# Attention kernel: value products of two key blocks issued as one run, behind the second block's score products

## What was changed

In the loop over key blocks of a head, `weigh` is no longer called for every block. It is called twice in a row in every odd block, for the two blocks before. `turn_out` of the head before moves from block 1 to block 2.

```diff
                 for kb in range(KB):
                     scores(g, m, kb, 1)
-                    if kb > 0:
+                    if kb == 1 and not first:
+                        weigh(g - 1, m - 1, KB - 1)
+                    if kb % 2 == 1:
+                        if kb > 1:
+                            weigh(g, m, kb - 2)
                         weigh(g, m, kb - 1)
-                    elif not first:
-                        weigh(g - 1, m - 1, KB - 1)
                     if kb + 1 < KB:
                         scores(g, m, kb + 1, 0)
                     elif not last:
                         scores(g + 1, m + 1, 0, 0)
-                    if kb == 1 and not first:
+                    if kb == 2 and not first:
                         turn_out(g - 1, m - 1)
```

## The program it belongs to

```python
B, T, d = x.shape            # 2, 2048, 256
h = N_HEADS                  # 16
dh = d // h                  # 16
...
q = proj_h(v @ Wq.T)
k = proj_h(v @ Wk.T)
vv = jnp.transpose((v @ Wv.T).reshape(B, T, h, dh), (0, 2, 1, 3))
sc = (-jnp.einsum('bhqi,bhki->bhqk', q[..., :1], k[..., :1]) + jnp.einsum('bhqc,bhkc->bhqk', q[..., 1:], k[..., 1:])) / dh ** 0.5
at = jax.nn.softmax(sc, axis=-1)
out = jnp.einsum('bhqk,bhkc->bhqc', at, vv)
```

## Baseline

| | |
|---|---|
| median time (3 runs) | 1552.13 us (1550.77 to 1554.75) |
| span of the profiled execution | 1552.1 us |
| PE busy | 1417.7 us (91%) |
| ACT busy | 1174.6 us (76%) |
| DVE busy | 808.3 us (52%) |
| exponential, ACT L531 | 1024 instructions, 1021 ns for one |
| window 800 to 1000 us | PE busy 196.90 us, ACT busy 169.55 us, granted clock 0.99 |

### One profiled run, no edit

How to read it: one execution, slowest core, us unless ns; L and a number is a source line. 1 busy time by engine, 2 the same in 40 slices (tenths; PEclk the granted TensorE clock), 3 DMA queues, 4 the chain that set the end, 5 groups by cost and what they waited for, 6 DMA issues and landing times.

```text
span 1552.1 us, 23791 instructions
## 1 busy us (share of the span) xinstructions
PE 1417.7 (91%) x7776; PEld 464.6 (30%) x7776; DVE 808.3 (52%) x1538; ACT 1174.6 (76%) x1390; POOL 121.2 (8%) x136
## 2 busy tenths in 40 slices
PE   2885879999999999999999999999999999987885
PEld 1442312222222222222222222222222222435564
DVE  5885844444434444434444434444444444468988
ACT  3463378888878888878888878888888888666473
POOL 1232300000000000000000000000000001112103
PEclk9988989999999999999999999999999999998998
DMA  4333310000000000000000000000000000000003
GB/s 158 79 82 103 79 45 21 22 22 29 27 26 19 25 23 21 21 22 22 21 21 22 21 22 21 21 23 29 27 21 24 23 21 1 1 1 1 1 1 108
DMA packets 31492, 49.41 MB, mean 32 GB/s; under 512 B 2856, under 2 KB 25256, under 8 KB 31400
## 3 DMA queue, kind: packets, MB, share of 16 engines
q1 hardware_dynamic: 31399, 48.05, 10.2%
HBM read 31.26 MB, written 16.78 MB: 31 GB/s over the span
## 4 chain that ended last, share of the span: by engine, by line
PE 78%; DVE 12%; issue 4%; ACT 3%; DMA 1%; POOL 1%; SPq 1%; DVEq 0%; ACTq 0%; POOLq 0%
PE ps L1242 33%; PE ps L1231 33%; PE ps L1184 7%; DVE stats L650 2%; PE ps L1140 2%; PE ps L1147 2%; DVE work L1033 1%; DVE v_sb L994 1%; DVE y_sb L994 1%; PE ps L1250 1%; DMA k_parts<-parts 1%; DVE parts L759 1%; DVE y_sb L694 1%; DVE parts L761 1%; ACT work L531 1%
## 5 line engine op out<-in xcount | busy, mean ns | idle before, releaser
L531 ACT ACTIVATE work<-ps 128x1024 f32<-128x1024 f32 x1024 | 996.8, 1021 | 193.4 <-PE ps L1231 187.4
L792 DVE TENSOR_REDUCE group_max<-ps 128x1 f32<-128x512 f32 x512 | 344.9, 689 | 482.6 <-PE ps L1184 481.7
L1242 PE MATMUL ps<-work,v_head 128*32 128x512 f32 x4096 | 550.8, 610 | 0.4 <-ACT work L531 0.4
L1231 PE MATMUL ps<-q_two,k_two 112*128 112x512 bf16 x1408 | 426.1, 386 | 18.8 <-issue 12.7
L1231 PEld LDWEIGHTS ps<-q_two,k_two 112*128 112x128 bf16 x1408 | 105.1, 98 | 410.7 <-ACT work L531 329.6
L1231 PE MATMUL ps<-parts 112*128 112x512 bf16 x640 | 191.7, 382 | 0.6
L1242 PEld LDWEIGHTS ps<-work,v_head 128*32 128x32 f32 x4096 | 80.9, 108 | 220.7 <-issue 216.0
L1184 PE MATMUL ps<-group_sums,q_two 96*128 96x512 bf16 x352 | 124.4, 382 | 18.8 <-DMA q_two<-q_parts 8.4
L310 POOL TENSOR_TENSOR v_head<-v_sb,one_col 128x256 f32<-128x256 f32 x32 | 19.8, 619 | 1081.7 <-PE ps L1242 1081.7
L1231 PEld LDWEIGHTS ps<-parts 112*128 112x128 bf16 x640 | 47.5, 97 | 176.3 <-ACT work L531 149.9
L439 ACT ACTIVATE square<-work 120x512 f32<-120x512 f32 x32 | 20.1, 628 | 74.7 <-DVE work L754 74.6
(11 more groups left out here) (151 smaller groups left out, 994.3 us busy)
## 6 DMA issues: line engine op xcount, KB each, us to landing
q_parts<-parts SPq DMA_DIRECT2D x16, 360.0 KB, 3.0
k_parts<-parts SPq DMA_DIRECT2D x16, 360.0 KB, 3.1
k_two<-k_parts SPq DMA_DIRECT2D x22, 192.0 KB
q_two<-q_parts SPq DMA_DIRECT2D x22, 192.0 KB
x_sb<-in_x SPq DMA_DIRECT2D x8, 512.0 KB, 7.7
out<-y_sb SPq DMA_DIRECT2D x8, 512.0 KB, 3.0
k_two<-k_parts SPq DMA_DIRECT2D x22, 128.0 KB
q_two<-q_parts SPq DMA_DIRECT2D x22, 128.0 KB
```

Source lines behind the costliest of these rows:

```text
L531: nc.scalar.activation(probs[:, kb % 4, half * 2 * CT:(half + 1) * 2 * CT].rearrange("p (a q) -> p a q", a=2), ps[:, half * 2:half * 2 + 2 ...
L792: nc.vector.tensor_reduce(group_max[:, m % 2, j:j + 1], ps[:, bank, :], AX_X, ALU.max).then_inc(s_gmax, 1)
L1231: last = nc.tensor.matmul(ps[:, half * 2 + n, :], kT[m % 3][0:ROWS + KB, kb * P:(kb + 1) * P], qT[m % 3][0:ROWS + KB, q0:q0 + CT], start=T ...
L1242: last = nc.tensor.matmul(ps[c * VW:(c + 1) * VW, 6 + m % 2, :], v_head[:, m % 2, kb, :], probs[:, kb % 4, c * CT:(c + 1) * CT], start=(kb ...
```

## Timing with the edit

Run time went up by 10.1%.

| | before | after |
|---|---|---|
| median time | 1551.45 us (4 runs) | 1709.17 us (1707.47 to 1711.24, 4 runs) |
| ratio to before | | 1.101, 95% interval 1.099 to 1.1029 |
| span of the profiled execution | 1552.1 us | 1707.0 us |
| PE busy | 1417.7 us (91%) | 1415.7 us (83%) |
| ACT busy | 1174.6 us (76%) | 1147.5 us (67%) |

The change makes the kernel 158 us slower. Both kernels have 23791 instructions, and the busy time of TensorE is the same within 2 us, so the time came as idle time between instructions and not as work. The clock that TensorE was granted is 0.99 of full speed in the middle of the span in both, that is nearly always the higher of its two levels, 2.4 GHz.

The account below looks back on a forecast made before the run. The prediction took a PE and ACT loop of 4.37 us for two blocks to bound the kernel; 5.8 us more a head over 31 heads, 180 us, plus about 5 for the last head gave 1737 us, range 1690 to 1785.

Parts of the forecast that it names:

- a loop of 4.37 us for two blocks: Kernel before: PE and ACT pace each other through score product, value products, next scores and exponentials, 2.19 us a block.
- the 0.19 us from the end of an exponential to the next scores: Last term of the PE and ACT loop: next score product on that half starts about 0.19 us after the exponential ends.
- The pair of blocks after: Changed kernel, two blocks: 0.52 + 2.00 + 0.72 + 1.94 + 0.19 = 5.37 us, estimated 5.27 with the saving.
- a saved handover: Two value runs in a row save one change between kinds of products, estimated at 0.05 to 0.15 us.
- The waits in the even block: PE idles about 0.8 us before the next first-half scores and about 0.3 more ahead of the second half.
- the second group score of some blocks: In the changed kernel it falls into PE's slack; no separate size given.
- Turning the output: Turning out four tiles takes about 0.6 us and lengthens a head by some 0.3 us.
- The head and the sum: A head becomes 8 x 5.27 + 0.3 = 42.5 us against 36.7: 5.8 more, 180 us over 31 heads.
- The last head: Its other products can fill the gaps, so it adds about 5 us.
- The other side: PE's throughput sets the pace without stalls, each of 256 pairs saves 0.2 us: near 1500 us; chance of faster 0.04.
- The fall of the granted clock: Risk that new gaps on PE lower its granted clock and raise the time; no size given.

## Looking back

### Why the prediction was right, and where it was not

The prediction was 1737 us, 1690 to 1785, and slower with a chance of 0.94; the kernel took 1709.17 us. The direction and the cause of the loss held, one statement on the kernel before was wrong, and the term for a pair of blocks was too large.

**The main cause.** There are only two score halves, and a score product waits for the exponential of the same half. The change puts the value products of two blocks between the second-half scores of an odd block and the next first-half scores. During those 1.86 us TensorE makes no scores, ScalarE runs out of them and idles 1.33 us, until the next half is made; then TensorE has no value products for the even block and waits for exponentials instead. A pair of blocks takes 5.11 us where two blocks with one group score each took 4.38. That this is a loop with ScalarE, and not the run of two on TensorE, is shown by the exponentials cut to a quarter of their columns: the changed kernel fell from 1709.17 to 1505.29 us, the old one only from 1550.5 to 1537.74, and the changed order was then the faster one. With the two value products parted by a score product but both left in the odd block the kernel took 1669.97 us, so three quarters of the loss stay when the run is broken up and the blocks remain unevenly filled.

**What bounds the kernel before: wrong.** The prediction said that PE only looked full and that a loop of 4.37 us for two blocks, through the exponentials, set the pace. The rows allow another sum that it did not make: the starts of TensorE's own instructions follow one another without a gap, 0.44 + 0.22 + 0.53 + 1.00 = 2.19 us a block (first-half scores, one group score, second-half scores, value products). The exponentials have 0.5% of the chain that ended last in the middle of the span. With the exponentials cut to a quarter a block with one group score still took 2.19 us. With the group scores at half their columns the old kernel fell to 1505.38 us, and a block with one of them from 2.19 to 2.08 us, by the 0.11 that TensorE saved. The loop was there, but with slack. The step that misled was the 0.19 us from the end of an exponential to the next scores: the weight load had waited for ScalarE, but the matmul had waited for the group score in front of it. Where a score product really waits, in the kernel after, the time is 0.05 us. Apart from that term the wrong bound cost the forecast nothing, since the time of a head before was read from the trace and not built from the loop, and in the changed order the loop does rule.

**The pair of blocks after: right in its steps, 0.16 us too long.** The prediction put a pair at 5.37 us less a saved handover (the change from one kind of product to the other) of 0.05 to 0.15, 5.27 in all. Measured were, in one pair, 0.53 to the value products, 1.86 for the two, 0.72 to the exponentials and 1.99 for both of them with the wake-up: 5.10, and 5.11 from the exponentials of one pair to the next. The handover saved 0.14 (2.00 less 1.86), inside its estimate; 0.14 more came off with the wake-up, the time from the end of an exponential to the score product that waits for it, which is 0.05 and not 0.19. A page of the Trainium skill, TensorEngine Tiling (Array Packing), says under Key Properties that a change of the tiling mode drains TensorE. The trace agrees as far as it goes: score products use the whole array and value products strips of 32 columns, and two runs of value products in a row take 1.86 us where two with scores between them take 2.00. No run here separates a drain from other costs of the handover.

**The waits in the even block: right.** It forecast that PE would idle about 0.8 us ahead of the even block's next first-half scores and 0.3 ahead of the second-half ones; measured are 0.70 and 0.25, counted from start to start. It said that the second group score of some blocks would fall into that slack. All of them nearly do: cutting every group score to half its columns moved the changed kernel by 2 us, the old one by 45.

**Turning the output: somewhat too dear.** Turning out the output of the head before was to lengthen a head by 0.3 us; in its new place it takes 0.18.

**The head and the sum: 5.8 us a head forecast, 5.16 measured.** The head after was put at 42.5 us and measures 41.07, nearly all of it from the 8 pairs of blocks in a head. The head of before was put at 36.7 us, from 880 us over 24 heads. That mean holds the long heads, one in six (as 42.17 us); a head inside takes 35.90. The two misses partly cancel. The changed kernel has long heads too, but less so, which the sum did not have: with them a head is only 4.83 us longer on average (36.54 and 41.37 over 30 heads). The last head was put at 5 us; the whole stretch behind the last `shift_row` (an operation of VectorE, once a head), which holds it, grew by 8.3. In all the change cost 158 us where 185 were forecast.

**The other side: rightly held unlikely.** It had TensorE's throughput set the pace without stalls, near 1500 us. The first half of that was true of the kernel before; after the change the wait for the exponentials kept it from coming true. With these cut to a quarter, the changed kernel did end at 1505 us. The fall of the granted clock that the prediction named as a risk did not come: 0.99 in the middle of the span in both kernels.

The Trainium skill's page Perfetto Trace Analysis, section Optimization Strategy, says that the same gap repeated on the engine that should be saturated can mean too little SBUF or PSUM for the next tile. The trace agrees: TensorE's gap ahead of the first-half scores comes back in every pair, and it ends with the exponential that frees their two banks. A third place for a score half was not tried, so it is not shown that it would take the wait away.

### What to carry to other kernels

Work that fills an engine's waits is worth most where the waits are. Gathering it into one run saves a handover (0.14 us here) and can open a wait on both engines of a loop (0.73 us more for two blocks here, 5.11 in place of 4.38) when the buffer between them is only one step deep. Before grouping, add up three sums: each engine's own work, and the loop through the buffer with the whole group in it; the longest one sets the pace. And a weight load that waits does not show that its matmul waited: compare the starts of successive matmuls with what they cost back to back.

### What the runs showed that was not expected

The loop of TensorE and ScalarE was nearly as long as TensorE's own work in the kernel before: with the wake-up of 0.05 us the loop adds up to 0.52 + 1.00 + 0.72 + 1.94 + 0.05 = 4.23 us, against 4.38 of TensorE's own for two blocks with one group score each. In the last two blocks of a head, which have no group score, the loop rules already. From the timeline of the kernel before:

```profile
787.45 1.24 PE L1231 MATMUL ps<-q_two,k_two 112*128 112x512 bf16 x4
...
789.62 1.23 PE L1231 MATMUL ps<-q_two,k_two 112*128 112x512 bf16 x4
...
791.77 0.60 PE L1231 MATMUL ps<-q_two,k_two 112*128 112x512 bf16 x2
```

Two such blocks take 4.32 us (787.45 to 791.77), although TensorE's own work for them is only 2 x 1.97: with the exponentials cut to a quarter, the value products in the same place followed one another every 1.97 us.

The gaps did not cost clock: with TensorE busy for 173 of 200 us in place of 197, the granted clock stayed at 0.99.

The code is a loop over six heads, and every sixth head is long. In the kernel before, these heads took 41.42, 42.17, 40.30 and 38.76 us where the others take 35.90, between starts of VectorE's `shift_row` (672.14 and 714.31 around the second). In the kernel after they took 42.26, 43.56, 43.72 and 43.81 where the others take 41.07. So each costs 2.9 to 6.3 us before and 1.2 to 2.8 after. The period says that it is the restart of the loop; that was not tested, nor how much of it falls into the changed kernel's waits.
